# Slot rows loaded ahead of expert weights, and unused transposes before the first main products

**Profiler page.** How to read it: one execution, slowest core, us unless ns; L and a number is a source line. 1 busy time by engine, 2 the same in 40 slices (tenths; PEclk the granted TensorE clock), 3 DMA queues, 4 the chain that set the end, 5 groups by cost and what they waited for, 6 DMA issues and landing times.

```text
span 665.9 us, 15276 instructions
## 1 busy us (share of the span) xinstructions
PE 601.7 (90%) x4551; PEld 507.5 (76%) x4552; DVE 452.9 (68%) x948; ACT 375.7 (56%) x858; POOL 287.1 (43%) x274
## 2 busy tenths in 40 slices
PE   3999999999999999999979872899999999999980
PEld 2777788777877778777766532799999999999970
DVE  4676889999899999989997983254444444535330
ACT  4666778787788877887787852142424242424210
POOL 1222233330354413444763453165656574838331
PEclk9999999999999999999988975999999999999996
DMA  8700010111101131111332145565656574744432
GB/s 323 277 2 1 33 64 33 64 50 50 64 33 49 50 131 57 40 49 50 110 102 79 49 120 129 174 150 138 150 142 148 144 204 87 196 95 79 79 50 30
DMA packets 26767, 64.50 MB, mean 97 GB/s; under 512 B 5328, under 2 KB 5328, under 8 KB 24656
## 3 DMA queue, kind: packets, MB, share of 16 engines
q1 hardware_dynamic: 17328, 44.19, 19.3%
q0 software_dynamic: 9392, 19.70, 16.0%
HBM read 45.24 MB, written 18.78 MB: 96 GB/s over the span
## 4 chain that ended last, share of the span: by engine, by line
PE 81%; issue 6%; DMA 5%; DVE 3%; POOL 2%; ACT 2%; POOLq 0%; SPq 0%; DVEq 0%; ACTq 0%
PE qk_ps L542 11%; PE qk_ps L543 11%; PE qk_ps L544 11%; PE t L548 7%; PE att L629 4%; PE vp L542 4%; PE vp L544 4%; PE vp L543 4%; PE att L542 3%; PE att L543 3%; PE att L544 3%; PE att L634 3%; PE att L621 3%; PE qk_ps L548 2%; PE att L640 2%
## 5 line engine op out<-in xcount | busy, mean ns | idle before, releaser
L542 PE MATMUL qk_ps<-wbig,xnT_hi 128*128 (+2 forms) x400 | 146.9, 367 | 11.1 <-issue 5.0
L543 PE MATMUL qk_ps<-wbig,xnT_hi 128*128 (+2 forms) x400 | 140.2, 350 | 0.0
L544 PE MATMUL qk_ps<-wbig,xnT_lo 128*128 (+2 forms) x400 | 140.1, 350 | 0.0
L542 PEld LDWEIGHTS qk_ps<-wbig,xnT_hi 128*128 128x128 f32 x400 | 76.7, 192 | 18.9 <-issue 14.8
L544 PEld LDWEIGHTS qk_ps<-wbig,xnT_lo 128*128 128x128 f32 x400 | 76.7, 192 | 5.9
L543 PEld LDWEIGHTS qk_ps<-wbig,xnT_hi 128*128 128x128 f32 x400 | 76.9, 192 | 4.1
L261 POOL TENSOR_TENSOR yT<-num,rden 128x512 f32<-128x512 f32 x16 | 21.1, 1319 | 126.1 <-issue 112.4
L913 ACT ACTIVATE scratch<-att,nb 128x128 f32<-128x128 f32 x256 | 73.7, 394 | 2.7 <-DVE nb L1304 2.7
L1118 ACT ACTIVATE kA<-qk_ps 128x352 f32<-128x352 f32 x34 | 15.8, 464 | 92.1 <-PE qk_ps L544 92.1
L1625 DVE TENSOR_TENSOR qT<-qk_ps,kA 128x352 f32<-128x352 f32 x34 | 17.9, 525 | 71.5 <-ACT kA L1118 71.5
L369 POOL DMA_INDIRECT y_out<-o_sb,ids_out x34 | 54.7, 1608 | 5.7 <-issue 5.1
(11 more groups left out here) (198 smaller groups left out, 1501.1 us busy)
## 6 DMA issues: line engine op xcount, KB each, us to landing
wraw<-w_moe SPq DMA_DIRECT2D x16, 1088.0 KB, 5.5
vT<-ctxT SPq DMA_DIRECT2D x16, 256.0 KB, 2.7
ctx_rows<-ctx SPq DMA_DIRECT2D x16, 256.0 KB, 3.0
y_out<-xres SPq DMA_DIRECT2D x16, 256.0 KB, 2.1
x3n_rows<-x3n SPq DMA_DIRECT2D x16, 256.0 KB, 2.0
xres<-x SPq DMA_DIRECT2D x2, 1536.0 KB, 13.9
scratch<-w_qkv SPq DMA_DIRECT2D x4, 512.0 KB, 7.4
scratch<-w_qkv SPq DMA_DIRECT2D x1, 1024.0 KB, 10.9
```

The source lines that it names most:

```text
L542: pe.matmul(dst, hi[:, k, :], w_hi, start=first, stop=False)
L543: pe.matmul(dst, hi[:, k, :], w_lo, start=False, stop=False)
L544: return pe.matmul(dst, lo[:, k, :], w_hi, start=False, stop=last)
```

**Old kernel.**

| what | value |
|---|---|
| median of three runs | 664.96 us |
| profiled execution: its own time, its span | 667.64 us, 665.9 us |
| TensorE busy (PE) | 601.7 us, 90% of the span |
| VectorE, ScalarE, GpSimd busy | 452.9, 375.7, 287.1 us |
| share of the chain that ended last: PE, issue, DMA | 81%, 6%, 5% |
| expert 1's second half issued, slot-row loads issued from | 397.96 us, 398.39 us |
| first token numbers taken (VectorE) | 405.05 us |
| first four main transposes (PE) | 409.78 us, 1.09 us long |
| longest wait of PE from 395 us on (for the first gather) | 11.9 us |
| PE busy from 460 to 560 us | 100.00 of 100.00 us |

**Task.**

```python
x = x + attn(layernorm(x), w_qkv, w_proj)
x = x + wkv(16, 128, 512, w, u, layernorm(x), ctx)     # scan over time
xn = layernorm(x)
scores = einsum('btd,ed->bte', xn, Wg)
topk_s, topk_i = top_k(scores, 2)
w = softmax(topk_s) spread over the 8 experts
for e in range(8):
    h = silu(xn @ W1[e].T) * (xn @ W2[e].T)            # 512 -> 352
    y = y + w[..., e:e+1] * (h @ W3[e].T)              # 352 -> 512
x = x + y
```

**Modification.** SyncE issues the first of the eight slot-row loads before the second half of expert 1's weights. TensorE, once the slot starts have been computed and the first slot-row load has landed, does sixteen transposes of `x3n` into the PSUM tile `vp`, which nothing reads. VectorE waits for a semaphore of its own before its loop over the slots.

```diff
             load_second(0)
+            slot_rows_in(0)
             load_second(1)
-            slot_rows_in(0)
             for e in range(1, E):
                 slot_rows_in(e)
...
+            def idle_turns():
+                pe.wait_ge(s["begins_ok"], 1)
+                pe.wait_ge(s["tokens_in"], 16)
+                for _ in range(4):
+                    turn(vp[:], x3n)
...
             early_down(2)
+            idle_turns()
             main_x()
             main_gate_up()
             pe.wait_ge(s["tab_set"], 1)
...
             main_h()
+            dve.wait_ge(s["tab_set"], 1)
             slots(dve, moe)
```

**After the run.** The edit saved 1.0% of the run time.

The changed kernel took 658.88 us, the median of 20 runs (657.25 to 666.6), against 666.94 us for 20 runs of the kernel before. The ratio, taken over all runs and not from the two medians (which lie 8.1 us apart), is 0.9897, with a 95% interval of 0.9873 to 0.9921: 1.0% or 6.9 us faster, 5.3 to 8.5 us.

What follows compares the result with a forecast made beforehand. It took the chain of waits at the change, and TensorE behind it nearly to the end, as the limit. Savings of 3 + 1.5 to 2.2 + 0.7, some 5.5 us of 664.96, gave 659.5 us, range 656.5 to 663.

Steps and rivals of the forecast that it cites:

- The first term: At the first main gather: slot rows issued first land 3 to 5 us sooner; the gather, slowed by weights, keeps 3 us.
- The second term: First gate and up products: transposes raise the clock, sparing about 17 matmuls 0.13 us each; 1.5 to 2.2 us counted.
- first assumption: Before the first main gather lands: sixteen transposes run on the slow clock, taking about 4.4 us from near 401.
- second assumption: Between transposes and first products: the clock is up when products start despite short gaps, two chances in three.
- The third term: At the later gather that took 7.20 us, costing TensorE 1.4 us: the collision may go or come back; 0.7 us counted.
- TensorE was the limit behind this place: Behind the changed place TensorE is the limit nearly to the end, so time saved should reach the end.
- VectorE's added wait: Vector engine's new wait: it is for something the engine did itself long before, so it costs nothing.

**Why the total came out right and one of its three terms did not.**

**The main cause.** The kernel became faster because the first slot-row load was issued ahead of half an expert's weights. With that order alone, and no added transposes, it took 659.21 us against 667.79 us (ratio 0.9893, 0.9851 to 0.9935); with both parts 658.88 us against 666.94 us (0.9897, 0.9873 to 0.9921). The added transposes show no gain.

**The first term, 3 us for the earlier slot rows and gather, held, and was a little low.** The first token numbers were taken 5.69 us sooner (3.97 us after the last scatter of slot rows instead of 9.66), where 3 to 5 us had been forecast. Of that, 4.9 us is the load itself (1.7 us instead of 6.6), and 0.86 us comes from its issue: in the old order it stood on SyncE behind a DMA that waited for the last early product. The gather gave back 1.85 us of it, as the forecast had said it would in kind: it took 5.53 us beside the weight load, and 3.68 us in the kernel before, where it came after it. The net is 3.84 us.

The Trainium skill, "DMA: Bandwidth & Descriptors", section "Queues, rings and completion order", says that each DMA engine consumes the descriptors of one ring in ring order and takes turns between the queues. This case agrees with both. Behind the weights, in the same queue, the load took 6.6 us; ahead of them 1.7 us. And from 398 to 399 us the changed kernel's two queues moved about as many packets each, the weights on the first, and on the second packets of some 2 KB, which are rows of a scatter of early outputs issued ahead of the gather, whose own packets have some 4 KB (queue, packets, MB, share of the 16 DMA engines):

```profile
q1 hardware_dynamic: 33, 0.29, 70.5%
q0 software_dynamic: 32, 0.07, 35.2%
```

How the weights slow the gather is not settled by this. With 52 transposes in place of 16 that scatter had landed by 398.2 us, and from 398 to 400 us the weights' queue moved 94 packets and the gather's none; the gather, started at 397.16, still took 5.81 us. So the scatter is not needed for the slowing, and taking turns alone does not explain it.

**The second term, 1.5 to 2.2 us from a faster clock, is the step that failed: it was 0.** The forecast let the sixteen transposes run at half clock for about 4.4 us, end as the gather lands, and leave the clock up for the first products; it gave this two chances in three. Its first assumption was already wrong. With the slot rows sooner, TensorE had stood idle for only 1.4 us, the clock was still at 1.00, and the transposes took 1.94 us. (The 4.4 us were too high for half clock too: with the loads in the old order, twelve of the transposes took 2.56 us at 0.50, which is 3.4 us for sixteen.) In the changed kernel they ended at 398.04, and TensorE then waited 4.67 us for the gather. In that wait the clock fell to 0.50, the four main transposes took 1.09 us as before, and 17 products ran at 0.29 us, against 16 before. From the first main transposes to the end of the first products it took 9.03 us with the unused transposes, 8.87 us with the new order alone, and 8.89 us in the kernel before.

The forecast's second assumption, that short gaps would not cost the clock, fell too. With 52 transposes, up to 1.05 us before the landing, the clock stayed up through the main transposes and then fell in the 1.6 us in which ScalarE and VectorE prepare the operands; that saved 1.4 us and not 2.2. With the sixteen transposes and the loads in the old order, they lifted the clock at 404.7 us and it was down again at 408.4, before the products.

The Trainium skill, "TensorE: Matmul & The Clock Gate", section "HAM oscillation — how this bites in real kernels", describes the pattern: short bursts of matmuls with waits for DMA between them, each burst beginning at the low clock. The trace agrees for the longer wait: the granted clock was 1.00 in the burst that ended at 398.04 and 0.50 in the one that began at 402.71, after 4.67 us; the burst behind the wait of 1.39 us, at 396.10, began at 1.00.

**The third term, 0.7 us for a later collision, was 1.55 us.** In the kernel before, a later gather started 0.20 us before expert 2's weight load and took 7.20 us; TensorE waited 1.44 us for it:

```profile
422.55 0.97 POOL L340 DMA_INDIRECT xn<-x3n_rows,idg  x1 [0.45 <-issue]
422.75 21.15 SPq L446 DMA_DIRECT2D wraw<-w_moe  x3
429.79 0.66 PE L548 MATMUL t<-cst,xn 128*128 128x128 f32 x4 [1.44 <-DMA xn<-x3n_rows,idg]
```

The same stretch of the changed kernel:

```profile
415.62 0.97 POOL L340 DMA_INDIRECT xn<-x3n_rows,idg  x1 [0.45 <-issue]
417.15 25.00 SPq L446 DMA_DIRECT2D wraw<-w_moe  x4
421.31 0.60 PE L548 MATMUL t<-cst,xn 128*128 128x128 f32 x4
```

The gather moved ahead by more than the remaining slot-row loads, behind which the weight load waits. It got a start of 1.53 us, and TensorE did not wait for it. The wait was there in both traces with the loads in the old order (1.44 us, and 1.82 us with the sixteen transposes added), and in none of the four with the new one, with no, 16 or 52 transposes or with 52 and twelve more; only in the last of these did TensorE wait for the gather after it, for 0.3 us.

**The sum.** The forecast had 3 + (1.5 to 2.2) + 0.7, some 5.5 us. The traces give 3.84 - 0.14 (8.89 to 9.03 us for the stage of the first products) + 1.55 = 5.25 us between the last scatter of slot rows and the fourth main transposes, and another 0.3 us from there to the end: two terms that were too low made up for one that was not there, which is luck. So is how near the time came: the forecast took its 5.5 us from 664.96 us, the median of the first three runs of the kernel before, while twenty runs gave 666.94. From there the same gain gives 661.4 us, not 659.5; the base was 2.0 us too low, and the timed gain, 6.9 us (5.3 to 8.5), larger than forecast. The traces account for the lower part of that gain. The two profiles differ by 3.2 us more, from a spell of half clock near 350 us that one run had, ahead of all that was changed; a lowered clock there (0.57 to 0.79 from 349 to 357 us) is in three of the six traces, with either order of the loads, and nothing that the change touches runs before it.

**The other points.** TensorE was the limit behind this place, as said: the time saved before 421 us reached the end of the kernel (236.1 us from the fourth main transposes to the end before, 235.8 after). VectorE's added wait cost nothing that the trace shows: the semaphore was set at 396.2 us, long before its loop over the slots.

**What to carry to other kernels.**

A small load that decides what comes next should be issued ahead of a big one on the same queue; look also at what the big one waits for, since that wait holds the small one back as well. Filler work does not by itself keep TensorE's clock up: here, when it ended 4.67 us before the next work it gained nothing, and with gaps of 1 to 2.3 us left around it 6 to 10 products were still slow. Read the granted clock in the window right before the products that are to profit. Before two profiles are compared, line them up at an event ahead of the change, so that a difference that was there already is not counted.

**What the runs showed of the hardware.**

The clock fell with short gaps as well as with long ones, and not always in the gap. In the kernel with 52 transposes, gaps of 1.05 and 1.6 us with four transposes between them were enough, after 5.87 us of work at 1.00. In the kernel with twelve more transposes in the second gap, TensorE waited 2.3 us, worked again for 0.8 us at full clock, and the granted clock went from 1.00 to 0.50 while it was busy; it came back at about 411.1 us. In the full change the clock was still at 1.00 when 1.4 us of idle time ended, and at 0.50 after 4.67 us. How much work it takes, and when, to hold it was not settled here.
